# Where the resampling windows come from: a position-major grid in memory instead of padded copies and turns

**Trace summary.** The page is one execution under the profiler, slowest core; times in us unless marked ns, Lnnn a source line. Parts: engine busy times, 40 slices in busy tenths (PEclk is TensorE's granted clock), DMA queues, the critical chain, the costliest instruction groups (busy, mean ns, idle before and its releaser), DMA issues.

```text
span 548.5 us, 7779 instructions; the slowest of 8 cores (545.0 to 548.5 us)
## 1 busy us (share of the span) xinstructions
PE 501.0 (91%) x2963; PEld 437.6 (80%) x2963; DVE 333.2 (61%) x735; ACT 227.1 (41%) x389; POOL 148.8 (27%) x243
## 2 busy tenths in 40 slices
PE   0496998897999999999999999888999999999996
PEld 0264998887588888898999999877588888999996
DVE  3782477896632277988564658894631367665564
ACT  0310444284321025575665533473430035765563
POOL 5340083566242001201070044664260001200000
PEclk9978798999999999999999999999999999999999
DMA  8742902000110213001151100000100000010102
GB/s 171 230 134 68 285 27 76 2 1 2 51 27 6 76 39 116 1 2 39 42 167 54 39 1 0 2 0 24 44 15 5 1 0 2 1 39 0 39 1 78
DMA packets 16789, 26.17 MB, mean 48 GB/s; under 512 B 5229, under 2 KB 6013, under 8 KB 16753
## 3 DMA queue, kind: packets, MB, share of 16 engines
q1 hardware_dynamic: 11756, 17.25, 10.4%
q10 hardware_dynamic: 4997, 8.43, 5.3%
HBM read 19.10 MB, written 4.90 MB: 44 GB/s over the span
## 4 chain that ended last, share of the span: by engine, by line
PE 75%; DVE 15%; DMA 5%; ACT 2%; issue 1%; POOL 0%; SPq 0%; ACTq 0%; DVEq 0%
PE psum L1550 67%; PE psum L1836 7%; DMA reg_a<-in_w1T 2%; DMA xin<-in_x 1%; DVE reg_f_r L413 1%; DVE reg_y L1110 1%; DVE reg_a_r L1350 1%; DVE reg_a L1289 1%; DVE reg_y L1273 1%; DVE reg_f_r L1430 1%; DVE reg_m_r L1350 1%; DVE reg_y L1298 1%; ACT reg_a L799 1%; DVE qmax L1297 1%; DVE x_r L1315 1%
## 5 line engine op out<-in xcount | busy, mean ns | idle before, releaser
L1430 DVE TENSOR_TENSOR reg_f_r<-psum,reg_f_r 117x512 fp32r<-117x512 f32 x90 | 61.9, 689 | 61.8 <-ACT reg_f_r L799 61.7
L799 ACT ACTIVATE reg_f_r<-psum 117x512 fp32r<-117x512 f32 x90 | 53.7, 598 | 57.4 <-PE psum L1836 56.8
L1550 PEld LDWEIGHTS psum<-op_dn,reg_y 128*128 128x128 f32 x512 | 67.0, 191 | 6.1 <-DVE reg_y L1464 0.7
L1550 PE MATMUL psum<-reg_a_r,reg_f_r 128*128 128x392 f32 x264 | 65.4, 348 | 4.3 <-DVE reg_a_r L1350 2.8
L1550 PE MATMUL psum<-op_dn,reg_y 128*128 128x117 f32 (+5 forms) x512 | 66.6, 272 | 0.0
L1550 PE MATMUL psum<-reg_f_r,op_up 119*128 119x512 f32 x192 | 60.0, 421 | 0.8 <-DVE reg_f_r L1430 0.8
L988 ACT ACTIVATE reg_y<-psum 128x512 f32<-128x512 f32 x90 | 53.8, 597 | 16.8 <-PE psum L1550 9.6
L1836 PE MATMUL psum<-ident,reg_a 128*117 128x128 f32 x360 | 55.8, 279 | 0.2
L1550 PEld LDWEIGHTS psum<-reg_a_r,reg_f_r 128*128 128x128 f32 x264 | 48.5, 191 | 5.7 <-issue 4.5
L1836 PEld LDWEIGHTS psum<-ident,reg_a 128*117 128x117 f32 x360 | 45.5, 182 | 1.6 <-DVE x L1445 1.0
L972 ACT ACTIVATE reg_a<-x,small 128x416 f32<-128x416 f32 (+2 forms) x24 | 15.1, 671 | 69.0 <-DVE small L1103 69.0
(11 more groups left out here) (207 smaller groups left out, 991.9 us busy)
## 6 DMA issues: line engine op xcount, KB each, us to landing
xin<-in_x SPq DMA_DIRECT2D x8, 512.0 KB, 4.8
reg_a<-in_x_turned SPq DMA_DIRECT2D x4, 1024.0 KB, 7.6
out<-x SPq DMA_DIRECT2D x16, 256.0 KB
reg_a<-in_proj ACTq DMA_DIRECT2D x1, 1024.0 KB, 8.5
reg_a<-in_w1T ACTq DMA_DIRECT2D x1, 1024.0 KB, 11.1
reg_y<-in_pwT ACTq DMA_DIRECT2D x1, 1024.0 KB, 11.2
w_k<-in_wk ACTq DMA_DIRECT2D x1, 1024.0 KB, 7.0
w_q<-in_wq ACTq DMA_DIRECT2D x1, 1024.0 KB, 9.7
```

The costliest lines, as they stand in the source:

```text
L799: return act.activation(out_, in_, ACT.Copy, scale=scale)
L1430: dve.tensor_tensor(win_lo[0:WIN_N, s % 2, :], psum[0:WIN_N, 4 + s % 2, :], win_hi[0:WIN_N, s % 2, :].bitcast(F32), ALU.subtract).then_inc ...
L1550: return pe.matmul(out_, lhsT, rhs, start=start, stop=stop, **kw)
```

**Timings so far.**

- time, median of 3 runs: 550.8 us (550.25 to 551.62)
- the profiled execution: 550.52 us
- span of its slowest core: 548.5 us
- TensorE busy: 501.0 us (91%)
- VectorE busy: 333.2 us (61%)
- ScalarE busy: 227.1 us (41%)
- GpSimd busy: 148.8 us (27%)
- turns by `cut` (L1836), 360: 55.8 us busy
- DMA, whole span: 26.17 MB, mean 48 GB/s

**Task.**

```python
x = x + _L0_conv_ref(_gn(x), ...)          # agent attention, proj, enh1, enh2
x = x + _L1_conv_ref(_gn(x), bias, up_filter, down_filter)

def _L1_conv_ref(x, bias, up_filter, down_filter):
    y = _upfirdn2d_sep(x, up_filter, UP, 1, PADDING, float(UP * UP))
    y = y + bias[None, :, None, None]
    y = jnp.where(y >= 0, y, y * SLOPE) * GAIN
    y = jnp.clip(y, -CLAMP, CLAMP)
    return _upfirdn2d_sep(y, down_filter, 1, DOWN, (0, 0, 0, 0), 1.0)
```

**Modification.** The padded copy goes, with its memsets and the four turns of every step. Each channel pair of the normalised x2 is written once as x2n, in blocks of eight rows with the columns outermost; TensorE turns each block (four 128 x 128 turns), ScalarE copies it, and two DMAs store it to a grid in memory of 48 x 48 positions, each a run of 256 channels (1 KB). The grid's border is zeroed once at the start. Each step then loads its two windows (99 to 117 positions) from the grid into one of seven buffers (raw), seven steps ahead, and the split reads raw instead of PSUM. The row sums of the second image's pooling move from VectorE to GpSimd; statistics of the second pass, loads and the PSUM banks of the small products are placed anew.

```diff
+def cell(pair, row, col):
+    return ((pair * GRID + col + GRID_LEFT) * GRID + row + GRID_TOP) * CELL
...
+            def store_block(b, pair, q):
+                sp.wait_ge(turn_ready, 2 * BLOCKS * b + BLOCKS * pair + q + 1)
+                for k in range(2):
+                    sp.dma_start(bass.AP(tensor=grid_dram.tensor, offset=cell(pair, BLOCK_ROWS * q, W // 2 * k),
+                                         ap=[[GRID * CELL, W // 2], [CELL, BLOCK_ROWS], [1, CELL]]),
+                                 turned[:, q, CELL * k:CELL * k + CELL]).then_inc(block_stored[q], 16)
+
+            def load_windows(b, s):
+                g = STEPS * b + s
+                if g >= RAW:
+                    sp.wait_ge(win_low, g - RAW + 1)
+                for j in range(2):
+                    pair, patch = UNITS[2 * s + j]
+                    for q in range(blocks_of(patch) + 1):
+                        sp.wait_ge(block_stored[q], 32 * (2 * b + pair + 1))
+                    k0, l0, rows, cols_ = window(*patch)
+                    down, right = [CELL, rows], [GRID * CELL, cols_]
+                    steps = [down, right] if patch[0] == RIGHT else [right, down]
+                    sp.dma_start(raw[0:rows * cols_, g % RAW, CELL * j:CELL * j + CELL],
+                                 bass.AP(tensor=grid_dram.tensor, offset=cell(pair, k0, l0), ap=steps + [[1, CELL]]))
+                        .then_inc(raw_load[g % RAW], 16)
...
-                    load_x(b + 1)
-                    load_pw()
+                    load_x(b + 1, (0, 1))
+                for q in range(BLOCKS):
+                    store_block(b, 0, q)
+                if b == 0:
+                    sp.wait_ge(border_zeroed, 16 * 8)
+                for s in range(RAW):
+                    load_windows(b, s)
...
+                for s in range(RAW, STEPS):
+                    load_windows(b, s)
+                    if s in STORE1_AT:
+                        store_block(b, 1, STORE1_AT.index(s))
...
-                border(0)
-                border(1)
...
+                    if s in NEXT_ROWS_AT:
...
+                        for i in NEXT_ROWS_AT[s]:
+                            region_rows(i)
...
-                    act.wait_ge(win_made, STEPS * b + s + 1)
-                    copy(win_hi[0:WIN_N, s % 2, :], psum[0:WIN_N, 4 + s % 2, :]).then_inc(win_high, 1)
+                    g = STEPS * b + s
+                    act.wait_ge(raw_load[g % RAW], 16 * raw_loads(g))
+                    if s >= 2:
+                        act.wait_ge(up_made, g - 1)
+                    copy(win_hi[0:WIN_N, s % 2, :], raw[0:WIN_N, g % RAW, :]).then_inc(win_high, 1)
...
+                def turn_copy(pair, q):
+                    act.wait_ge(turn_made, 2 * BLOCKS * b + BLOCKS * pair + q + 1)
+                    if pair:
+                        act.wait_ge(block_stored[q], 32 * (2 * b + 1))
+                    copy(turned[:, q], psum[:, 4 + q % 2, :]).then_inc(turn_ready, 1)
...
-                    dve.tensor_tensor(win_lo[0:WIN_N, s % 2, :], psum[0:WIN_N, 4 + s % 2, :],
+                    dve.tensor_tensor(win_lo[0:WIN_N, s % 2, :], raw[0:WIN_N, (STEPS * b + s) % RAW, :],
                                       win_hi[0:WIN_N, s % 2, :].bitcast(F32), ALU.subtract).then_inc(win_low, 1)
...
-                    if s in ROWS_AT:
...
-                        ins = pool_rows(ROWS_AT.index(s))
...
-                def cut(s):
-
-                    if s >= 2:
-                        pe.wait_ge(win_low, STEPS * b + s - 1)
-                    for j in range(2):
...
-                            ins = pe.transpose(psum[0:WIN_N, 4 + s % 2, at:at + P],
-                                               xpad_run[:, 2 * pair + c, start:start + WIN_N], ident[:])
-                    ins.then_inc(win_made, 1)
...
+                def turn_x2(pair, q):
...
+                    for k in range(2):
+                        for c in range(2):
+                            at = BLOCK_ROWS * W * q + P * k
+                            ins = pe.transpose(psum[:, 4 + q % 2, CELL * k + P * c:CELL * k + P * c + P], x2n[:, c, at:at + P], ident[:])
+                    ins.then_inc(turn_made, 1)
...
+                        if (i, k) == (4, 2):
+                            pe.wait_ge(x2_ready, NT * b + 4)
+                            group_stats(2 * b, 7, range(2), stat1_ready, gstat1_ready)
+                        if (i, k) in TURN0_AT:
+                            for q in TURN0_AT[i, k]:
+                                turn_x2(0, q)
...
-                    if s + 2 < STEPS:
-                        cut(s + 2)
+                    if TURN1_AT <= s < TURN1_AT + BLOCKS:
+                        turn_x2(1, s - TURN1_AT)
```

More of the change, by code:

```diff
@@ L69 @@
 STRIP_TAPS = 4 * (MR + MC)
[L70 to L75, removed]
+GRID, GRID_TOP, GRID_LEFT = 48, 7, 9
+CELL = 2 * P
+BLOCK_ROWS = 8
+BLOCKS = H // BLOCK_ROWS
 BANK_ROWS = HALF // W
@@ L120, with raw_loads @@
 RING = 4
-LAST_BN_AT, STAT1_AT, NORM1_AT, PAD1_AT = 1, 2, 3, 9
+RAW = 7
+def raw_loads(g):
+    return 2 * (g // RAW + 1)
+LAST_BN_AT, STAT1_AT, NORM1_AT, X2N_AT, TURN1_AT = 1, 2, 3, 9, 10
+TURN0_AT = {(5, 3): (0, 1), (6, 1): (2, 3)}
+STORE1_AT = (19, 20, 22, 23)
+PW_LOAD_AT, XT_LOAD_AT, OUT_AT, MIX_OUT_AT = RAW + 2, (26, 31), (27, 36), 32
 RSQRT_PARTS = 12
 NORM_PARTS, NORM_GAPS = RSQRT_PARTS + 4, 3
[L126 to L129, removed]
+ROWS_AT, BN_AT = (4, 5, 6, 7, 14, 17, 18), (9, 10, 13, 14)
+STAT_AT, NORM_AT, XN_AT = 15, 16, (26, 28, 30, 32)
+COLS_AT = {17: (0, 1), 18: (2, 3), 19: (4, 5), 20: (6,)}
+POOLED_AT, MIX_AT, CONV_AT, PW_AT, TURN_AT = 22, 24, 28, 36, 43
+NEXT_ROWS_AT = {4: (0, 1, 2, 3), 10: (4, 5, 6)}
 TAP_STEPS = 5
@@ L354, in build @@
         h1_made, h1_ready, o_made, x2_ready = sem("h1_made"), sem("h1_ready"), sem("o_made"), sem("x2_ready")
-        border_ready = sem("border_ready")
-        xpad_ready = [sem("xpad_ready_act"), sem("xpad_ready_dve"), sem("xpad_ready_pool")]
-        win_made, win_high, win_low = sem("win_made"), sem("win_high"), sem("win_low")
+        border_zeroed = sem("border_zeroed")
+        x2n_ready = [sem("x2n_ready_act"), sem("x2n_ready_dve"), sem("x2n_ready_pool")]
+        turn_made, turn_ready = sem("turn_made"), sem("turn_ready")
+        block_stored, raw_load = [sem(f"block_stored{q}") for q in range(BLOCKS)], [sem(f"raw_load{k}") for k in range(RAW)]
+        win_high, win_low = sem("win_high"), sem("win_low")
         up_made, leaky_ready = sem("up_made"), sem("leaky_ready")
@@ L413, in xT_low_part, with x2n_part @@
             return eng.tensor_tensor(xT_ring(n, 1), xT[:, n, :], xT_ring(n, 0).bitcast(F32), ALU.subtract)
[L415 to L425, removed]
+        def x2n_part(t, half):
+            of = x2[:, t, HALF * half:HALF * half + HALF].rearrange("p (b h w) -> p b w h", h=BLOCK_ROWS, w=W)
+            return x2n[:, t % 2, HALF * half:HALF * half + HALF].rearrange("p (b w h) -> p b w h", h=BLOCK_ROWS, w=W), of
         def seen(d):
@@ L435, in _, with load_x @@
         def _(sp):
-            def load_x(i):
-                for t in range(CT):
+            def load_x(i, ts=range(CT)):
+                for t in ts:
                     if i:
@@ L464, in agent_bounce, with clear_borders @@
                     sp.dma_start(at_in[AG * hh:AG * hh + AG, :, HD * hh:HD * hh + HD], src).then_inc(at_loaded, 16)
+            def clear_borders():
+                for pair in range(2):
+                    for row, rows in ((-GRID_TOP, GRID_TOP), (H, GRID - GRID_TOP - H)):
+                        sp.dma_start(bass.AP(tensor=grid_dram.tensor, offset=cell(pair, row, -GRID_LEFT),
+                                             ap=[[GRID * CELL, GRID], [CELL, rows], [1, CELL]]),
+                                     border(GRID, rows)).then_inc(border_zeroed, 16)
+                    for col, n in ((-GRID_LEFT, GRID_LEFT), (W, GRID - GRID_LEFT - W)):
+                        sp.dma_start(bass.AP(tensor=grid_dram.tensor, offset=cell(pair, 0, col),
+                                             ap=[[CELL, H], [GRID * CELL, n], [1, CELL]]),
+                                     border(H, n)).then_inc(border_zeroed, 16)
@@ new lines, in border @@
+            def border(rows, n):
+                zero = agg[0:rows].rearrange("p t a -> p (t a)")[:, 0:CELL]
+                return zero.rearrange("p (o c) -> p o c", o=1).broadcast_to([rows, n, CELL])
+            def store_block(b, pair, q):
[4 more added lines that the diff above has]
+                                 turned[:, q, CELL * k:CELL * k + CELL]).then_inc(block_stored[q], 16)
@@ L545, in image @@
                 if ahead:
-                    load_x(b + 1)
-                    load_pw()
-                store(b, 0, 0)
-                if ahead:
-                    mix_bounce(b + 1)
-                store(b, 0, 1)
+                    load_x(b + 1, (0, 1))
[5 more added lines that the diff above has]
+                    load_windows(b, s)
```

(117 more changed lines are left out.)

82 lines of the change are left out of this document (35 added, 47 removed).

**Forecast.** TensorE was taken to bound the resampling steps: 550.8 us - 39.6 (turns removed) + 7.0 (turns added) + 4 (VectorE, first image) + 3 (first windows) = 525 us, range 515 to 541.

**Outcome.** Run time went up by 3.3%.

The changed kernel takes 570.7 us (median of 4 runs) against 551.0 us before: the ratio is 1.033, with a 95% interval of 1.030 to 1.036. It is slower by about 3%; 525 us was forecast. One of the four executions (579.5 us) ran in a slower state, with a lower granted clock on two cores; the ratios and intervals in this document compare executions outside it.

The account below looks back on a forecast made before the run.

Parts of the forecast that it names:

- The turns hold 0.44 us of each 2.02 us step, so a step becomes about 1.6 us: Resampling steps, on TensorE: taking the turns out of all 90 steps saves 39.6 us; 16 added groups cost about 7.0 us.
- the sum: Whole kernel: 550.8 us less 39.6 for turns removed, plus 7.0 for turns added, 4 for VectorE, 3 for first windows: 525.
- The transfers keep up: 234 packets of 78 ns over sixteen engines are 1.1 us a step: Window loads of each step: up to 234 runs of 1 KB take 1.1 us, under the step's 1.6 us.
- Seven steps are loaded ahead: Window loads: besides taking 1.1 us against a 1.6 us step, they are issued seven steps ahead, so transfers should keep up.
- Slower, if packets cost twice as much or spread badly, at 575 us: Window loads: a step waits some 2.3 us for its windows, kernel about 575 us; chance of slower 0.12.
- VectorE in the first image gives back 4 us: First image's steps: VectorE, busy 9.43 of 10 us over one stretch, is pressed by shorter steps; 4 us of gain lost.
- The first windows cost 1.5 us an image: Start of each image's steps: store and load through memory, about 3 us each, mostly hidden; 1.5 us an image, 3 together.

**Why the prediction was wrong.**

The main cause: the windows are issued by one queue, SyncE's, and issuing one load holds it for 0.78 us; with what lies between two of them it is 0.905 us from one to the next. Two loads a step are 1.81 us, plus the stores of the blocks; TensorE's steps would need 1.58 us. So the queue set the pace, at 95.0 us for the second image (91.3 us before), and TensorE idled. With one window load a step instead of two the kernel took 536.5 us, with all loads at half the bytes 563.0 us, as changed 570.7 us: same bytes in the first two, half the issues (and packets) in the first. With 38 of the 180 loads issued by ScalarE's queue instead, loads, packets and bytes unchanged, it took 552.5 us. Between the changed kernel and the one with one load a step the spans of the slowest cores differ by 33.2 us (567.0 and 533.8), 18.4 us of it in the second image's steps and 13.3 us in the first's.

Step by step:

- *The turns hold 0.44 us of each 2.02 us step, so a step becomes about 1.6 us.* Right: undisturbed steps take 1.58 us. With one load a step the second image shrank from 91.3 to 76.6 us; by the sum it is 91.3 - 43 x 0.44 + 4 x 0.44 = 74.1 us (two of an image's 45 groups of turns, and four of its eight new ones, lie ahead of this stretch).
- *The transfers keep up: 234 packets of 78 ns over sixteen engines are 1.1 us a step.* This is the step that failed. The packets were even cheaper, 59 ns. What was left out is the queue that issues them: here an issue costs the same time whatever the bytes. Forty loads took 36.19 us with 1 KB runs and 36.19 us with 512 B runs. The trace of the kernel before had such prices. Twelve transfers of 60 KB held SyncE's queue for a median of 780 ns, and the timeline has 0.82 us from one start to the next (145.52 to 146.34); four loads of 119 KB held it for 367 ns:

```profile
L517 SPq DMA_DIRECT2D reg_a_r<-reg_a_r x12: 779/780/2102, 143.9 to 398.4; - x12
L512 SPq DMA_DIRECT2D reg_a_r<-strip_up_scratch x4: 278/367/434, 135.5 to 379.7; - x4
```

  Two a step at the dearer price are 1.64 us, as long as the step that was forecast (about 1.6 us) before any store is counted; but the prediction priced packets alone.
- *Seven steps are loaded ahead.* The lead did not help: the first seven steps' loads alone took 12.46 us to issue, and TensorE began its first up product 5.3 us after the first of them; later a supply slower than the demand leaves nothing to build a lead from.
- *Slower, if packets cost twice as much or spread badly, at 575 us.* Near the measured time by luck, since the mechanism was another.
- *VectorE in the first image gives back 4 us.* Mis-sized. There VectorE and GpSimd also prepare the second image, and with only half the loads the first image still took 99.0 us on the slowest core (94.3 us on the fastest), against 100.7 us before; by TensorE's work alone it should have been 100.7 - 43 x 0.44 + 4 x 0.44 = 83.5 us. So some 11 to 15 us came back, not 4. Four things of it show in the traces. TensorE waited 2.4 us for GpSimd's half of the second pair's x2n with one load a step, 5.9 us with no loads after the first seven steps, since GpSimd had the row sums. Putting the sums back on VectorE moved the wait to VectorE (9.90 of 10 us busy in one stretch) without a gain that could be seen. VectorE's split, which now reads both its inputs from SBUF instead of one from PSUM, got slower where GpSimd worked beside it: 0.67 to 0.69 us before, 0.88 to 0.98 us now in the steps with the agents' taps. And TensorE's granted clock was 0.85, 0.81, 0.75 and 0.91 in four stretches of 10 us of that image (one load a step, slowest core), worth some 6.8 us (an estimate from these shares). What share each has stays open.
- *The first windows cost 1.5 us an image.* Of the right size as far as it can be read: the first up product of the first image starts at 210.0 us, before at 209.1 us, and from the first image's last down product to the second's first up product it is 144.8 us, before 142.7 us. That is 3.0 us together, as given back, though other work lies in it too.

The Trainium skill, in "DMA: Bandwidth & Descriptors", section "Issuing engines are not separate DMA queues", says that issuing from several engines at once only saves the sequencer's time to initiate the DMA, "which is usually small relative to the DMA itself". The measurement agrees with the first half and not with the second: an issue held the queue for 0.78 us, while the 117 packets of such a load, 59 ns each over sixteen engines, are 0.43 us (an estimate). That time was the bound, and moving 38 of the 180 loads to ScalarE's queue took the kernel from 570.7 to 552.5 us.

A rival looked good in the trace: after its longer waits TensorE's granted clock was 0.50 (1.2 of 2.4 GHz), and a step at that clock took 3.0 us (219.02 to 222.01 from one step's up products to the next's). If buffers had filled meanwhile and stopped the queue, the low clock would have cost time by itself. In the second image it did not: the queue issued its 90 loads at 0.91 us each, against 0.89 us where no buffer can hold it up. With useless products that kept the clock at 1.00, that image took 97.0 us instead of 95.0 and the kernel 576.5 us, so a kept clock brought nothing, though by an estimate (97.3 us) TensorE's own work set that time. In the first image the low clock may have cost some of the 11.6 us; no run separates it.

**What to carry to other kernels.**

Count transfers as well as bytes: a loop that loads its operands has a limit at transfers per step times the time that one issue holds its queue, here 2 x 0.905 us. Buffers for seven steps and loads of half the bytes did not move it; a second queue did, and fewer loads did (tried with half of the windows left out; larger loads were not tried). Look in the trace of the old kernel for what an issue holds, and for other work on the same queue: a wait on it stops the loads behind it too. When a step gets shorter, check every engine's and queue's work per step against the new length, in each image apart, since the slack of the old length hid it. And when the clock of TensorE falls after waits, look whether what it waited for ran without a pause: if it did, as the queue did here in the second image, the low clock sets nothing.

**What the runs showed of the hardware.**

A load of 110 or 117 partitions from the grid held SyncE's queue for a median of 782 ns and ScalarE's for 802 ns. Half the bytes left it at 782 ns, and so did half as many loads with pauses between them; a store of 128 partitions held it for 580 ns. In the kernel before, a transfer of 60 KB held it for 780 ns and a load of 119 KB for 367 ns, so it does not go by size. What it does go by was not tried.

VectorE's split of 117 x 512 depends on where its input lies when GpSimd works beside it. Timeline of the kernel after, VectorE and then GpSimd, in the steps with the agents' taps:

```profile
289.33 0.69 DVE L1514 TENSOR_TENSOR reg_f_r<-reg_a,reg_f_r 117x512 fp32r<-117x512 f32 x1 [0.35 <-ACT reg_f_r L868]
...
292.39 0.91 DVE L1514 TENSOR_TENSOR reg_f_r<-reg_a,reg_f_r 117x512 fp32r<-117x512 f32 x1 [1.75 <-ACT reg_f_r L868]
...
294.46 0.98 DVE L1514 TENSOR_TENSOR reg_f_r<-reg_a,reg_f_r 117x512 fp32r<-117x512 f32 x1
```
```profile
289.43 0.93 POOL L721 TENSOR_TENSOR reg_m<-reg_m,tapw 128x168 f32<-128x168 f32 x1
...
291.13 0.47 POOL L721 TENSOR_TENSOR reg_m<-reg_m,tapw 128x168 f32<-128x168 f32 x1
...
294.97 0.76 POOL L721 TENSOR_TENSOR reg_m<-reg_m,tapw 128x144 f32<-128x144 f32 x1
```

With raw and the high part both in SBUF the split took 0.91 and 0.98 us where a GpSimd operation had begun before it. Where the split had begun first (289.33) it kept its 0.69 us, and the tap that began during it took 0.93 us, one of the same size alone 0.47 us. In the kernel before, with one input in PSUM, the splits beside the same taps took 0.68 to 0.69 us. The Trainium skill, in "SBUF — State Buffer", section "SBUF: two separate sides", says that a VectorE operation with two SBUF inputs and a GpSimd operation that reads SBUF exclude each other on a shared pair of ports. The traces agree with it for the split: the later of the two grew where they met, and the split grew only with two SBUF inputs. The clamp, with one input, grew beside the taps in both kernels (0.58 to 0.63 us before, 0.65 to 0.72 us after, 0.42 us alone).
